# GpSimd's sum of the exponentials in a graph attention layer: by head and without a wait for VectorE's masks

## What was changed

GpSimd adds one head (512 columns) at a time, waits for that head's exponential alone, and no longer waits for the two masks. The accumulating DMA still moves two heads. `pair_added` now counts heads, and ScalarE waits for each head's own sum.

```diff
-                        for hp in range(2):
-                            part_ = slice(2 * hp * CHUNK, 2 * (hp + 1) * CHUNK)
-
-                            pool.wait_ge(exp_done, HEADS * (NT * c + 2 * q + 1) + 2 * hp + 2)
+                        for h in range(HEADS):
+                            part_ = slice(h * CHUNK, (h + 1) * CHUNK)
+
+                            pool.wait_ge(exp_done, HEADS * (NT * c + 2 * q + 1) + h + 1)
...
                             elif q > 1:
-                                pool.wait_ge(sum_in[hp], 16 * (MOVED * c + q - 1))
-
-                            pool.wait_ge(mask_t_ready, min(PAIRS * c + q + 3, PAIRS * NC))
-                            pool.wait_ge(mask_q_ready, min(4 * (QT * (c + 1) + 1) + q + 2, 4 * NT))
+                                pool.wait_ge(sum_in[h // 2], 16 * (MOVED * c + q - 1))
                             pool.tensor_tensor((E_pair if q else E_sum)[:, part_], E[:, q % 2, part_],
                                                E[:, 2 + q % 2, part_], ALU.add).then_inc(pair_added, 1)
-                            if 1 <= q <= MOVED:
-
-                                pool.wait_ge(pair_added, 2 * (PAIRS * c + q) + hp + 1)
-                                pool.dma_start(E_sum[:, part_], E_pair[:, part_], accum_op=ALU.add)\
-                                    .then_inc(sum_in[hp], 16)
+                            if 1 <= q <= MOVED and h % 2 == 1:
+
+                                both = slice((h - 1) * CHUNK, (h + 1) * CHUNK)
+                                pool.wait_ge(pair_added, HEADS * (PAIRS * c + q) + h + 1)
+                                pool.dma_start(E_sum[:, both], E_pair[:, both], accum_op=ALU.add)\
+                                    .then_inc(sum_in[h // 2], 16)
...
-                            if h % 2 == 0:
-                                at_least(act, pair_added, 2 * (PAIRS * c + q - 2) + h // 2 + 1)
+                            at_least(act, pair_added, HEADS * (PAIRS * c + q - 2) + h + 1)
...
-                        pe.wait_ge(pair_added, 2 * PAIRS * (c + 1))
+                        pe.wait_ge(pair_added, HEADS * PAIRS * (c + 1))
```

## The program it belongs to

```python
attn = jnp.einsum('nhc,mhc->hnm', q, k) / np.float32(np.sqrt(C))
mask = adj == 0.0
neg = jnp.where(mask[None], -jnp.inf, attn)
m = jnp.max(neg, axis=-1, keepdims=True)
...
e = jnp.where(mask[None], 0.0, jnp.exp(neg - jnp.where(all_inf, 0.0, m)))
denom = jnp.sum(e, axis=-1, keepdims=True)
alpha = e / jnp.where(denom == 0.0, 1.0, denom)
out = jnp.einsum('hnm,mhc->hnc', alpha, v)
...
beta = jax.nn.sigmoid(jnp.concatenate([out, x_r, out - x_r], axis=-1) @ Wb)
return beta * x_r + (1.0 - beta) * out
```

## Baseline

| what | value |
|---|---|
| median of 3 runs | 3094.91 us (3093.98 to 3101.45) |
| the profiled execution's own time, and its span | 3098.43 us, 3096.5 us |
| busy: TensorE, VectorE, ScalarE, GpSimd | 92%, 79%, 56%, 54% |
| sum of 2 heads, `E_pair` (L939), 240 times, mean | 2494 ns |
| issue of the accumulating DMA on GpSimd (L944), mean | 899 ns |
| that DMA, median from issue to landing | 5.2 us |
| 2200 to 2800 us: exponentials (L1008), mean | 491 of 1,024, 595 ns |
| 2200 to 2800 us: `mask_t` (L1228), mean | 62 of them, 879 ns |
| 2200 to 2800 us: `mask_q` (L1233), mean | 62 of them, 722 ns |
| chain of waits, share of the span: DMA `E_sum<-E_pair`, sum L939 | 8%, 7% |

### Its profile

The page is one execution under the profiler, slowest core; times in us unless marked ns, Lnnn a source line. Parts: engine busy times, 40 slices in busy tenths (PEclk is TensorE's granted clock), DMA queues, the critical chain, the costliest instruction groups (busy, mean ns, idle before and its releaser), DMA issues. The chain is left out here.

```text
span 3096.5 us, 40466 instructions
## 1 busy us (share of the span) xinstructions
PE 2851.9 (92%) x12588; PEld 1802.9 (58%) x12588; DVE 2460.0 (79%) x3676; ACT 1720.7 (56%) x1852; POOL 1671.7 (54%) x1046
## 2 busy tenths in 40 slices
PE   8999999999999998989998779898989999989885
PEld 6788777887787776768876444343434443434321
DVE  6888987888888978778887988697979797968631
ACT  5676666666665665657664024554454555445553
POOL 4445555654654443445543116666666666666775
PEclk9999999999999999999999779999999999999987
DMA  9999998999997876879996448788887878777774
GB/s 366 343 342 349 338 344 314 346 334 335 355 341 279 316 290 223 284 246 358 352 335 226 121 139 214 194 214 197 204 207 197 213 201 209 198 200 200 169 172 100
DMA packets 173399, 802.49 MB, mean 259 GB/s; under 512 B 18241, under 2 KB 23745, under 8 KB 107713
## 3 DMA queue, kind: packets, MB, share of 16 engines
q1 hardware_dynamic: 139296, 681.63, 61.6%
q0 software_dynamic: 32256, 117.45, 19.6%
q10 hardware_dynamic: 1696, 1.58, 0.2%
HBM read 674.77 MB, written 2.10 MB: 219 GB/s over the span
## 5 line engine op out<-in xcount | busy, mean ns | idle before, releaser
L550 DVE TENSOR_TENSOR adj_lo<-raw,adj_hi 128x2048 fp32r<-128x2048 f32 x512 | 1200.2, 2363 | 247.6 <-ACT adj_hi L370 240.9
L370 ACT ACTIVATE adj_hi<-raw 128x2048 fp32r<-128x2048 f32 x512 | 978.4, 1916 | 491.6 <-DMA raw<-adj_t_dram 338.1
L1008 ACT ACTIVATE E<-psum 128x512 f32<-128x512 f32 x1024 | 575.5, 595 | 579.9 <-PE psum L1117 433.0
L939 POOL TENSOR_TENSOR E_pair<-E 128x1024 f32<-128x1024 f32 x240 | 598.6, 2494 | 304.1 <-DMA E_sum<-E_pair 131.0
L1255 DVE CUSTOM_DVE_ANT_0 masked<-psum,mask_q 128x512 bf16<-128x512 f32 x896 | 570.7, 685 | 110.5 <-PE psum L1075 106.8
L450 PE MATMUL psum<-adj_hi,x_hi 128*128 128x512 f32 x2048 | 587.3, 409 | 37.9 <-POOL x_lo L333 18.5
L1117 PE MATMUL psum<-QB,K 98*128 98x512 f32 x1024 | 583.4, 604 | 0.0
L457 PE MATMUL psum<-adj_lo,x_hi 128*128 128x512 f32 x2048 | 556.5, 394 | 15.8 <-DVE adj_lo L550 15.6
L453 PE MATMUL psum<-adj_hi,x_lo 128*128 128x512 f32 x2048 | 557.7, 395 | 3.5 <-issue 3.5
L1115 PE MATMUL psum<-mask_t,ident_b 128*128 128x512 bf16 x1024 | 413.0, 403 | 68.7 <-ACT E L1008 68.2
L450 PEld LDWEIGHTS psum<-adj_hi,x_hi 128*128 128x128 f32 x2048 | 385.1, 191 | 150.3 <-issue 40.2
(11 more groups left out here) (149 smaller groups left out, 2044.3 us busy)
## 6 DMA issues: line engine op xcount, KB each, us to landing
raw<-adj_t_dram SPq DMA_DIRECT2D x448, 1024.0 KB, 7.1
E_sum<-E_pair POOLq DMA_DIRECT2D x224, 512.0 KB, 5.2
raw<-adj_dram SPq DMA_DIRECT2D x64, 1024.0 KB, 6.9
raw_q<-adj_dram SPq DMA_DIRECT2D x128, 512.0 KB, 5.0
raw_t<-adj_t_dram SPq DMA_DIRECT2D x128, 512.0 KB, 4.5
K<-E SPq DMA_DIRECT2D x96, 64.0 KB, 2.0
out_dram<-y SPq DMA_DIRECT2D x8, 256.0 KB, 2.5
w_sb<-weights_dram ACTq DMA_DIRECT2D x1, 960.0 KB, 8.5
```

What stands on the lines that cost most here:

```text
L370: act.activation(adj_hi[:, slot, :], raw[:, slot, :], ACT.Copy, **sums)\
L550: nc.vector.tensor_tensor(adj_lo[:, slot, :], raw[:, slot, :], adj_hi[:, slot, :].bitcast(F32), ALU.subtract)\
L939: pool.tensor_tensor((E_pair if q else E_sum)[:, part_], E[:, q % 2, part_], E[:, 2 + q % 2, part_], ALU.add).then_inc(pair_added, 1)
L1008: act.activation(E[:, exp_slot(t), h * CHUNK:(h + 1) * CHUNK], bank(h % 2), ACT.Exp)\
```

## Measured

New time over old: 1.0104, so slower.

The kernel got slower: 3127.82 us median of 7 runs (3118.39 to 3151.48) against 3096.87 us for the kernel before in 7 runs (3090.51 to 3113.03). The ratio, taken over all of these runs, is 1.0104, with a 95% interval of 1.0066 to 1.0142. The profiled execution took 3118.39 us, with a span of 3116.6 us, 20.1 us more than before; it is the shortest of the seven, so the traces show the direction and two thirds of the size.

What follows compares the result with a forecast made beforehand. The prediction took TensorE, over 90% busy, to bound the attention part. Minus 29 us of waiting for ScalarE and plus 13 us from delayed masks made minus 16 us: 3079 us, range 3045 to 3118.

Steps and rivals of the forecast that it cites:

- The mechanism of the cost: Attention part: VectorE's masks and GpSimd's sums seem to shut each other out; plus 13 us over 112 pairs.
- VectorE's idle fifth hides most; a quarter reaches TensorE.: Attention part: of 26 us more mask time in the stretch, a quarter delays TensorE; plus 13 us over 112 pairs.
- half of the masks meet one, and lose half of 1.27 us: VectorE's masks against GpSimd's sums: 124 masks lose 40 us in the stretch, against 14 us now.
- The gain: TensorE's wait for ScalarE in attention: no mask waits and an earlier freed head save 60% of 49 us, minus 29 us.
- 0.3 us of GpSimd a pair, which has idle time for it: GpSimd's sums in the attention part: splitting by head adds 0.3 us a pair, covered by idle time.
- The way to the slower side: Attention part: several sums shut out both masks, VectorE becomes the bound, 0.3 us a pair reaches TensorE beyond the gain: 3125 us.

## Review

### Why the prediction was wrong

The kernel was forecast at 3079 us and took 3127.82 us. The main cause of the loss is that masks of VectorE stand still behind sums of GpSimd once GpSimd no longer waits for them, and that TensorE waits for VectorE in turn. In the attention part the 112 `mask_q` went from 746 to 1306 ns on average, up to 3793 ns, and TensorE's wait for VectorE from 17.1 to 71.9 us, while its wait for ScalarE fell only from 68.2 to 27.5 us: 54.8 us more against 40.7 us less. With one wait of 4.9 us for `mask_t` itself that is 19.0 of the 20.1 us between the two profiled spans; TensorE's busy time in this part is the same. Taking the mask waits out alone, with sums of two heads as before, gave a ratio of 1.0095, as much as the whole change (1.0104, interval 1.0066 to 1.0142), while adding by head alone gave 1.0007. Putting one line of the waits back, that for `mask_t`, into the changed kernel gave 0.9981.

Point by point:

- **The mechanism of the cost was seen.** The prediction said that masks and sums shut each other out, and priced it. With the same masks in a form that took 1.2 us whatever the sums did, the waits made no difference (1.0148 without, 1.0160 with them). The Trainium skill, in "SBUF — State Buffer", section "Who interferes with whom", says of VectorE in a mode with two ports and GpSimd that "Whoever issues first gets the shared pair for the whole instruction; the other **fully blocks** (not throttle)". The trace agrees on the blocking: a mask stood still through 2.75 us of sums and ended 0.56 us behind them. On who is first it agrees in 84 of the 93 long masks, which started while a sum was running; the one with the 2.75 us of sums was recorded as starting 0.22 us before them. The same section exempts a `tensor_scalar` that also writes out its accumulator, and the runs agree (1.20 to 1.22 us for all 240).
- **The failed step: "VectorE's idle fifth hides most; a quarter reaches TensorE."** In the stretch from 2200 to 2800 us the prediction had 26 us more of mask time and 6 us of it on TensorE (13 us over 112 pairs). Measured there: 121 masks took 138.2 us (83.6 + 54.6), 55 us over 0.69 us each, against 14 us before, so 41 us more; and TensorE's wait for VectorE rose by 33 us (10.4 to 43.7), four fifths of it. Over the whole attention part it rose by 54.8 us. The idle fifth is an average, and it is not where the delays are: 24 of TensorE's 35 waits for VectorE, 59.5 of the 71.9 us, ended 0.7 us behind a `mask_q` of 1.8 us or more, and 39 us of them behind eight of 3.4 to 3.8 us. Before, no such wait had a long mask in front of it. At that place TensorE has at most four side banks to fill, and it takes its instructions in order, so it stops altogether. Moving `mask_q` one tile later in VectorE's order shows this from the other side: VectorE's busy time stayed at 2548.9 us, but TensorE's wait for it fell from 71.9 to 46.5 us, and the ratio from 1.0104 to 1.0024. The length of one delay does not decide it alone: the kernel before also had 13 masks over 2 us, mostly `mask_t`, and TensorE waited 17.1 us; and evenly slow masks of 1.2 us made it wait 72.7 us.
- **Also too small: "half of the masks meet one, and lose half of 1.27 us".** Fewer masks were held up, 45 of 121 in the stretch took over 0.9 us, but each of these lost 1.2 us and not 0.6. The usual one lost 1.1 us, waited for one sum and came in before the next (42 of the 56 long masks that met two sums); 13 of 240 took more than 2 us and waited for two. The masks lost 55 us in the stretch where the prediction had 40. The loss of time is nearly the same with sums of 1,024 columns (1.0095).
- **The gain was put on the right wait, but half of its reason failed.** The prediction took 60% of TensorE's 49 us of waiting for ScalarE, 29 us, as saved, for two reasons: no wait for the masks, and a head that is free earlier. 40.7 us went. But with sums by head and both waits kept, TensorE still waited 64.2 of 68.2 us for ScalarE, so the earlier free head is worth nothing here: ScalarE's wait for GpSimd was 136.6 us, as before (135.1). It was the missing waits that lowered it, to 41.1 us in the change. How much of the 40.7 us is a gain and not just TensorE being late behind VectorE instead is not shown. The fastest kernel of all, with the wait for `mask_t` back, has nearly none of it (66.3 us), and with the slow accumulator masks taking the waits out lowered this wait from 44.7 to 23.5 us and did not change the time beyond the intervals.
- **"0.3 us of GpSimd a pair, which has idle time for it" held.** The shortest sum of 512 columns took 1.25 us (1.27 us was estimated), and sums by head with both waits kept cost nothing that can be measured (1.0007).
- **The way to the slower side was named, and its number came close by luck.** It had both masks of a pair shut out by several sums in turn, VectorE as the bound, and 3125 us. Masks were shut out, but mostly by one sum; VectorE did not become the bound (525 of 600 us busy in the stretch, TensorE 548). Its 0.3 us a pair over 112 pairs also makes 34 us and 3129 us, and in the forecast's sum a quarter of 26 us makes 12 us over 112 pairs and not 13; neither slip changes anything.

### What to carry to other kernels

A wait that looks needless, on work whose result the waiter does not use, can keep two engines off a resource that they share. Before taking it out, look at how many of the other engine's instructions take far longer than the shortest of their kind (here 30 of 240 masks before, 93 after), and not at the median. A delay on an engine with a fifth of idle time is not hidden by that average: what counts is where the delayed instruction stands, and which in-order engine stands behind it with how many buffers in between. If such a guard is needed, one at the first of several short instructions in a row can be enough: the wait for `mask_t` alone kept `mask_q` at 862 ns (1306 ns without it) and gave the fastest kernel here.

### What the runs showed of the hardware

- One wait guards two instructions: with GpSimd held only for `mask_t`, `mask_q`, which VectorE sends before `mask_t` has ended, was never more than 1.8 us long, and no mask took over 2 us. GpSimd's sum was recorded 0.27 us behind the start of `mask_q` and took its turn after it. The opposite had been expected.
- The two engines take turns more often than not: of the 56 long masks of the changed kernel that met two sums, 42 ran between the two. Thirteen waited for both, and why these did stays open.
- Other instructions of VectorE are held up too: the copy of 128x512 f32 to `xr` took 424 to 428 ns in the kernel before and up to 1457 ns in the changed one.
- In one of these thirteen, `mask_q` is recorded as starting at 2225.44 us, 0.22 us before the first sum, and yet it stood still behind it; GpSimd was issuing a DMA from 2225.00 to 2225.90 us then. Eight of the 93 long masks started in such an issue. So a record's start is not always the moment from which it excludes the other. What let the sum through first stays open.
- The accumulating DMA's median from issue to landing was 6.0 us with the changed kernel and 5.1 us with either guard in it (5.2 us before). Delayed masks are not the reason: with accumulator masks, which no sum delayed, it was 5.9 us without the waits and 4.8 us with them. What is stays open.
